# Moving taps, biases, a weight fold and attention steps between engines in a fused convolution, attention and expert kernel; the front dummy matmuls read a preset zero column

## The chip, the cores and the metric

One Trainium2 chip, 8 cores. Each core handles one image of the batch with its own copy of the program; the cores exchange nothing. The metric is device microseconds of the slowest core.

## What is computed

For each image (128 channels by 16 x 16 pixels) the reference computes:

```
x = x + conv_attention(groupnorm32(x))   # channel layernorm, q/k/v = dwconv3x3(conv1x1(.)),
                                         # q softmax over a head's 16 channels, k softmax over pixels,
                                         # ctx = k^T v, out = q ctx, silu, conv1x1
t = tokens(x)                            # 256 tokens x 128
t = t + window_attention(layernorm(t))   # 16 window tokens attend to themselves and 15 features each;
                                         # 240 features attend to 17 neighbours (zero padded) and
                                         # to their window token; out @ W_out + b_out
t = t + moe(layernorm(t))                # top 2 of 8 experts, 128 -> 512 -> 128, exact gelu
```

## The kernel before

Channels lie on the 128 partitions and the 256 pixels on the free axis, so every tile is 128 x 256. The order of the work on each engine is written out by hand: one block of code for each of SyncE, TensorE, ScalarE, GpSimd and VectorE, with semaphores between them. An engine runs its block in order, so what stands ahead of a waiting instruction delays what stands behind it.

**Front (to about 13 us).** VectorE fills constants (L907 to L911), among them `idle`, a zero tile of 128 x 256 that TensorE's dummy matmuls read (`keep_clock`, L409 to L412). Eleven dummies run first, then one behind the two group-mean matmuls (L418, L419), then three behind the group-variance matmul (L422). They write bank 7, which nobody reads then. The first real matmul, L418, needs the image's statistics (`mv`, L917), so the image's DMA. Then L427 centres, L433 gives the channel variance, and L436, L437 and L438 are the 1x1 convolutions of q, k and v. VectorE scales their results (L932, L934, L954), in the order q, k, v.

**Depthwise convolutions (13 to 20 us).** For q all nine taps are matmuls with diagonal matrices (L446, `depthwise`; 18 matmuls, two hardware passes each). For k all nine taps are VectorE instructions (`key_tap`, L937 to L951), in two chains: even taps add up in bank 1, odd ones in bank 4. For v six taps (two of the three image columns) are matmuls and the other three are VectorE's (`value_tap`, L968 to L977); their sum `v_part` is added by L466. ScalarE makes shifted copies of q and v (`side_copies`, L736, L737) and between them rounds expert weights to the high part of a split (`high_weights`, L717). GpSimd makes the low parts (`low_weights`, L866, 16 tiles).

**Fold.** Between the depthwise matmuls of q and v, TensorE multiplies two weight matrices by the centring matrix (L456, L457); ScalarE copies them out as `folded` (L745).

**Linear attention (20 to 26 us).** `ctx` (L476), `context` (L995), `lin` (L488), silu, then L491 and L492. VectorE makes `X1` with the output bias (L1000). Rank-1 matmuls put the value bias of the attention into bank 4 (`local_bias`, L481, four groups of keys, through `key_valid`) and into bank 7 (L505). Masks are preset into PSUM by identity matmuls (L485, L489, L502, L547).

**Window attention (26 to 41 us).** Local scores (L519), softmax of the features in two halves (`local_sum`, `local_reciprocal`, `local_divide`), window softmax, `owm` (L1050), window-token scores (L550), their maximum `negwmax` (L1057) and `wbias` (L1059), the exponential (L796), transposes of the local weights `sl` (L405 called from L552 and L559) copied out as `plT` by ScalarE (L794) and VectorE (L1062), window values (L555) copied out as `vw` by ScalarE (L798), `gout` (L801), local outputs (L573, in two halves of key groups for each of 4 positions r), their masking to heads `att_local` (L807, L1072), and the projections (L589 to L598).

**Experts (43 us to the end).** L602 and L626 are the two layers, three passes each over high and low parts; VectorE makes the low parts of the hidden tiles (L1104) and the weighted sums (L1111). The router runs beside the first experts on VectorE and GpSimd; its result goes through HBM and comes back as `share` (L391).

## Time and profile before

| | |
|---|---|
| median of 3 runs | 74.44 us (74.33 to 74.47) |
| profiled execution, its own time | 74.1 us |
| its slowest core, span from first to last instruction | 72.4 us |
| spans of the 8 cores | 71.3 to 72.4 us |
| PE, PEld busy | 87%, 76% |
| VectorE (DVE), ScalarE (ACT), GpSimd (POOL) busy | 62%, 65%, 52% |

The times below are us from the start of the slowest core's span (core 0) unless another core is named. PE is TensorE's matmuls, PEld its weight loads. A timeline row has start, duration, engine, line, operation, names, shape, count, and in brackets the idle time ahead of it with what ended it. Consecutive matmuls overlap in the records, because each record holds the drain of the array too.

### The profile page before, as it was taken

The numbers are of one execution on the slowest core, as the hardware profiler recorded it, in microseconds if no ns is written. First come the engines' busy times: TensorE is split into PE (matmuls) and PEld (weight loads), VectorE is DVE, ScalarE is ACT, GpSimd is POOL, SyncE is SP. The second block draws the span as 40 slices with busy tenths as digits, with TensorE's granted clock in tenths as the row PEclk, the third lists the DMA queues.
The fourth block names the chain that finished last, engine by engine and source line by source line (L and its number), as shares of the span: only waits on it lengthen the run. The fifth ranks groups of instructions, "written<-read, shape, count | busy, mean of one in ns | idle before, by whom it ended". The sixth has DMA issues, their size and how long they took to land.

```text
span 72.4 us, 1744 instructions; the slowest of 8 cores (71.3 to 72.4 us)
## 1 busy us (share of the span) xinstructions
PE 63.3 (87%) x630; PEld 54.9 (76%) x630; DVE 44.7 (62%) x122; ACT 47.0 (65%) x111; POOL 37.5 (52%) x55
## 2 busy tenths in 40 slices
PE   2969899999998999999589869999799999999900
PEld 2958578999976577777468539999699999999700
DVE  4034024799962048657955027897499679999970
ACT  3304259892779996776374987989657977978000
POOL 2915999999996733005800694037740027648100
PEclk9999999999999999999999999999999999999996
DMA  0976899999930000000000000000001474000002
GB/s 1 273 179 179 296 318 330 282 339 350 321 111 2 0 0 0 9 9 0 0 0 9 0 0 0 0 9 0 0 5 35 112 290 143 14 0 0 0 0 72
DMA packets 2780, 6.67 MB, mean 92 GB/s; under 512 B 450, under 2 KB 979, under 8 KB 2772
## 3 DMA queue, kind: packets, MB, share of 16 engines
q1 hardware_dynamic: 2480, 6.42, 28.0%
q10 hardware_dynamic: 292, 0.15, 0.8%
q8 instruction: 5, 0.08, 0.5%
q14 instruction: 3, 0.02, 0.1%
HBM read 6.43 MB, written 0.14 MB: 91 GB/s over the span
## 4 chain that ended last, share of the span: by engine, by line
PE 60%; DVE 14%; ACT 7%; issue 6%; DMA 4%; POOL 4%; DVEq 0%; ACTq 0%
PE bank L602 10%; PE bank L446 9%; PE bank L626 8%; DMA X<-in_x 4%; DVE hid_split_lo L1104 4%; DVE prod_y L1111 2%; PE bank L405 2%; PE bank L427 2%; PE bank L433 2%; PE bank L519 2%; DVE wbias L1059 2%; PE bank L481 1%; PE bank L573 1%; ACT w_split_hi L717 1%; ACT att_local L807 1%
## 5 line engine op out<-in xcount | busy, mean ns | idle before, releaser
L866 POOL TENSOR_TENSOR w_split_lo<-expert,w_split_hi 128x512 fp32r<-128x512 f32 x16 | 20.0, 1276 | 12.6 <-ACT w_split_hi L717 12.6
L824 ACT ACTIVATE hid<-bank,expert 128x256 f32<-128x256 f32 x32 | 13.6, 480 | 3.9 <-PE bank L602 3.9
L1104 DVE TENSOR_TENSOR hid_split_lo<-hid,hid_split_hi 128x512 fp32r<-128x512 f32 (+1 forms) x19 | 12.8, 692 | 0.3
L901 POOL TENSOR_TENSOR X<-X,prod_y 128x256 f32<-128x256 f32 x6 | 5.5, 919 | 8.4 <-DVE prod_y L1111 8.0
L602 PE MATMUL bank<-hs_split_hi,w_split_hi 128*128 128x256 f32 x32 | 9.0, 285 | 0.8 <-DVE hs_split_hi L1079 0.8
L717 ACT ACTIVATE w_split_hi<-expert 128x512 fp32r<-128x512 f32 x16 | 9.4, 623 | 0.0
L602 PE MATMUL bank<-hs_split_hi,w_split_lo 128*128 128x256 f32 x32 | 8.9, 280 | 0.0
L602 PE MATMUL bank<-hs_split_lo,w_split_hi 128*128 128x256 f32 x32 | 8.7, 283 | 0.0
L626 PE MATMUL bank<-hid_split_hi,w_split_hi 128*128 128x256 f32 x28 | 8.1, 288 | 0.0
L626 PE MATMUL bank<-hid_split_lo,w_split_hi 128*128 128x256 f32 x28 | 8.0, 287 | 0.0
L626 PE MATMUL bank<-hid_split_hi,w_split_lo 128*128 128x256 f32 x28 | 7.8, 279 | 0.0
L826 ACT ACTIVATE hid_split_hi<-bank,expert 128x256 fp32r<-128x256 f32 x14 | 6.9, 494 | 0.0
L602 PEld LDWEIGHTS bank<-hs_split_hi,w_split_hi 128*128 128x128 f32 x32 | 6.0, 188 | 1.1 <-POOL w_split_lo L866 1.1
L602 PEld LDWEIGHTS bank<-hs_split_hi,w_split_lo 128*128 128x128 f32 x32 | 6.0, 188 | 0.0
L602 PEld LDWEIGHTS bank<-hs_split_lo,w_split_hi 128*128 128x128 f32 x32 | 5.9, 188 | 0.0
L412 PE MATMUL bank<-idle 128*128 128x256 f32 x15 | 4.3, 446 | 1.4 <-DVE idle L908 1.4
L626 PEld LDWEIGHTS bank<-hid_split_lo,w_split_hi 128*128 128x128 f32 x28 | 5.3, 188 | 0.2
L626 PEld LDWEIGHTS bank<-hid_split_hi,w_split_hi 128*128 128x128 f32 x28 | 5.3, 188 | 0.1
L626 PEld LDWEIGHTS bank<-hid_split_hi,w_split_lo 128*128 128x128 f32 x28 | 5.3, 188 | 0.0
L1095 DVE CAST hid_split_hi<-hid 128x512 fp32r<-128x512 f32 (+1 forms) x11 | 4.5, 411 | 1.0 <-ACT hid L824 1.0
L412 PEld LDWEIGHTS bank<-idle 128*128 128x128 f32 x15 | 3.5, 329 | 1.4 <-DVE idle L908 1.4
L446 PEld LDWEIGHTS bank<-diag,q_side 128*128 128x128 f32 x36 | 4.4, 198 | 0.2
(248 smaller groups left out, 140.5 us busy)
## 6 DMA issues: line engine op xcount, KB each, us to landing
expert<-in_expert SPq DMA_DIRECT2D x8, 514.5 KB, 11.2
share<-comb_rows SPq DMA_DIRECT2D x4, 256.0 KB, 5.4
con<-in_const SPq DMA_DIRECT2D x1, 342.0 KB, 9.2
attn_w<-in_attn SPq DMA_DIRECT2D x1, 324.0 KB, 8.8
conv_w<-in_conv SPq DMA_DIRECT2D x1, 199.0 KB, 3.0
taps_w<-in_taps ACTq DMA_DIRECT2D x1, 137.0 KB, 3.3
X<-in_x SPq DMA_DIRECT2D x1, 128.0 KB, 3.1
out<-X SPq DMA_DIRECT2D x1, 128.0 KB, 1.7
```

What stands on the lines that cost most here:

```text
L405: t = transpose(dst[:, k * C:(k + 1) * C], tile(src, first + k), ident)
L412: mm(P[i], idle[:, 0:C], idle[:, :], start=True, stop=True)
L446: t = mm(tile(out, half), neighbours(sides[x], x, y, half), tile(diag[m], 3 * n + y), start=(n == 0 and half == 0 and y == 0), stop=(m == ...
L602: return mm(P[f], tile(w_split[e][0][a], f), hs_split[b][:, :], start=(a, b) == PASSES[0], stop=(a, b) == PASSES[-1])
L626: t = mm(P[FT + e % Y_BANKS], tile(w_split[e][1][a], f), hid_split[e % 2][b][:, f * PIX:(f + 1) * PIX], start=(f == 0 and (a, b) == PASSES ...
L717: S(w_split[e][layer][0][:, :], raw_weight(e, layer), ACT.Copy).then_inc(w_hi, 1)
L824: S(hid[e % 2][:, pixel], P[f], ACT.Gelu, bias=b1(e, f)).then_inc(gelu_done, 1)
L826: S(hid_split[e % 2][0][:, pixel], P[f], ACT.Gelu, bias=b1(e, f)).then_inc(gelu_hi, 1)
L866: G.tensor_tensor(w_split[e][layer][1][:, :], raw_weight(e, layer), w_split[e][layer][0][:, :].bitcast(F32), ALU.subtract).then_inc(w_read ...
L901: G.tensor_tensor(X2[:, :], X2[:, :], prod_y[e % Y_BANKS][:, :], ALU.add).then_inc(added, 1)
L1095: V.tensor_copy(hid_split[e % 2][0][:, part], hid[e % 2][:, part]).then_inc(hid_hi, 1)
L1104: V.tensor_tensor(low, hid[e % 2][:, part], high.bitcast(F32), ALU.subtract).then_inc(hid_lo, 1)
```

## The change

It has these parts; the diff stands below, cut to its core.

- Dummies: the tile `idle` and its memset go. A dummy reads a [C,1] zero constant, set before the blocks begin, broadcast over 128 columns as weights and over 256 as moving data. No wait stands ahead of the first. There are 15, 1 and 4 of them instead of 11, 1 and 3.
- Taps: key tap 1 goes from VectorE to ScalarE. Value taps outside the matmuls become four (2, 5, 8 and 6): the first is ScalarE's, the others VectorE's; the depthwise matmuls of v lose one tap (two matmuls).
- Order: the v convolution (L438) runs behind the first third of q's depthwise matmuls; VectorE does key taps 0, 2, 3, 4 ahead of v's scaling. ScalarE's weight roundings move: three instead of two ahead of v's copies' end, one instead of two behind `att_local`, and the last two inside the experts. GpSimd's last two tiles (instead of the last one) stand behind the router.
- Bias: keys that are real need no bias any more, as softmax weights add up to 1: `W_out^T bv + bo` is added to the feature columns of X1 (`value_bias`, one column more of `folded`), the window columns still get `bo`; the pads are corrected with `-bv` (`minus_pad`), needed for the first and last group alone. `local_bias` runs twice instead of four times.
- Fold: the two matmuls and two new one-column ones stand behind `ctx`; VectorE copies the result. The mask preset of bank 2 (L485) moves behind the bank-7 bias.
- Attention: the transposes of the first half of `sl` and two of the four window-value matmuls stand ahead of L550; `local_divide(1)` stands ahead of `negwmax`; `negwmax` goes to a column of bank 5 (PSUM) instead of SBUF; VectorE copies `vw`, ScalarE the second half of `plT`; the wait for `gout` stands ahead of the last position of the first half of local outputs alone.

```diff
-KEY_VALID = ((_FEATURE >= 0) & (_FEATURE < FEA)).astype(np.float32)[None, :]
+KEY_VALID = ((_FEATURE >= 0) & (_FEATURE < FEA)).astype(np.float32)[None, :] - 1.0
...
-        folded = sb("folded", C, 2 * C)
-        conv_out_c, wout_c = folded[:, 0:C], folded[:, C:]
+        folded = sb("folded", C, 2 * C + 1)
+        conv_out_c, wout_c, value_bias = folded[:, 0:C], folded[:, C:2 * C], folded[:, 2 * C:]
...
+        VALUE_TAPS = (2, 5, 8, 6)
...
@@ TensorE
+            zero = nc.const_aps.tensor(0.0, [C, 1], F32).bitcast(F32R)
+
             def keep_clock(i, count):
 
                 for _ in range(count):
-                    mm(P[i], idle[:, 0:C], idle[:, :], start=True, stop=True)
-
-            pe.wait_ge(idle_set, 1)
-            keep_clock(7, 11)
+                    mm(P[i], zero.broadcast_to([C, C]), zero.broadcast_to([C, PIX]), start=True, stop=True)
+
+            keep_clock(7, 15)
...
-            keep_clock(7, 3)
+            keep_clock(7, 4)
...
-            mm(P[7], tile(first_w, 2), xc[:, :], start=True, stop=True).then_inc(v_first, 1)
...
-                    for y in range(3):
+                    for y in range(3 if (m, n) != (1, 1) else 2):
...
                 t = depthwise(0, P[0], q_side, n)
+                if n == 0:
+                    mm(P[7], tile(first_w, 2), xc[:, :], start=True, stop=True).then_inc(v_first, 1)
             t.then_inc(qT_ready, 1)
-            pe.wait_ge(attn_in, 16)
-            mm(bank[3][:, 0:C], conv_out_w, center, start=True, stop=True)
-            mm(bank[3][:, C:2 * C], wout_t, center, start=True, stop=True).then_inc(fold_made, 1)
...
-            pe.wait_ge(vt_part, 3)
+            pe.wait_ge(vt_part, 4)
...
-            mm(P[2], ident, const("wmask"), start=True, stop=False)
+            pe.wait_ge(attn_in, 16)
+            mm(bank[2][:, 0:C], conv_out_w, center, start=True, stop=True)
+            mm(bank[2][:, C:2 * C], wout_t, center, start=True, stop=True)
+            mm(bank[2][:, 2 * C:2 * C + 1], wout, col("bv"), start=True, stop=False)
+            mm(bank[2][:, 2 * C:2 * C + 1], ident, col("bo"), start=False, stop=True).then_inc(fold_made, 1)
             pe.wait_ge(qc_copied, 1)
...
             local_bias(0)
-            local_bias(1)
+            local_bias(NG - 1)
...
-            pe.wait_ge(x1_ready, 1)
+            pe.wait_ge(x1_ready, 2)
             for k in range(TILES):
                 mm(bank[7][:, k * C:(k + 1) * C], ones[0:1, :], bv[:, :], start=(k == 0), stop=False, skip_group_check=True)
-            local_bias(2)
-            local_bias(3)
+            mm(P[2], ident, const("wmask"), start=True, stop=False)
...
+            pe.wait_ge(pl_ready, 1)
+            turn(bank[2], sl, NG // 2).then_inc(plT_ready, 1)
+
+            def window_values(first, last):
+                for g in range(first, last):
+                    t = mm(bank[4][:, g * C:(g + 1) * C], tile(hwin, g), av_w, start=False, stop=True, skip_group_check=True)
+                return t
+
+            pe.wait_ge(hwin_ready, 2)
+            window_values(0, NG // 2)
             pe.wait_ge(aqs_ready, 1)
             pe.wait_ge(owm_ready, 1)
             mm(bank[5][:, 0:FEA], owm[:, :], aqs[:, :], start=False, stop=True).then_inc(ws_ready, 1)
-            pe.wait_ge(pl_ready, 1)
-            turn(bank[2], sl, NG // 2).then_inc(plT_ready, 1)
-            pe.wait_ge(hwin_ready, 2)
-            for g in range(NG):
-                t = mm(bank[4][:, g * C:(g + 1) * C], tile(hwin, g), av_w, start=False, stop=True, skip_group_check=True)
-            t.then_inc(vw_proj, 1)
+            window_values(NG // 2, NG).then_inc(vw_proj, 1)
...
-            pe.wait_ge(gout_ready, 1)
             for r in range(GB):
+                if r == GB - 1:
+                    pe.wait_ge(gout_ready, 1)
                 local_outputs(r, 0)
...
@@ ScalarE
             high_weights(0, 1)
             side_copies(q_side, q_side_ready)
-            high_weights(1, 2)
+            act.wait_ge(taps_in, 16)
+            act.wait_ge(kpad_ready, 1)
+            S(pixels(P[4]), shifted(kpad, 1), ACT.Copy, scale=k_taps[:, 1:2]).then_inc(kt_odd, 1)
+            high_weights(1, 3)
             side_copies(v_side, v_side_ready)
-            high_weights(2, 6)
-            act.wait_ge(fold_made, 1)
-            S(folded[:, :], P[3], ACT.Copy).then_inc(fold_copied, 1)
+            act.wait_ge(v_side_ready, 3)
+            S(P[7], value_image(0), ACT.Copy, scale=value_weight(0)).then_inc(vt_part, 1)
+            high_weights(3, 6)
...
-            act.wait_ge(vw_proj, 1)
-            S(vw[:, :], bank[4][:, :], ACT.Copy).then_inc(vw_ready, 1)
+            act.wait_ge(plT_ready, 2)
+            S(plT[:, PIX:], bank[2][:, PIX:], ACT.Copy).then_inc(plT_copied, 1)
...
-            high_weights(12, 14)
+            high_weights(12, 13)
...
-            high_weights(14, 15)
+            high_weights(13, 14)
...
-                    if (e, f) == (1, FT - 1):
-                        high_weights(15, 16)
+                    if e in (1, 2) and f == FT - 1:
+                        high_weights(13 + e, 14 + e)
...
@@ GpSimd
-            low_weights(10, 2 * NE - 1)
+            low_weights(10, 2 * NE - 2)
...
-            low_weights(2 * NE - 1, 2 * NE)
+            low_weights(2 * NE - 2, 2 * NE)
...
@@ VectorE
-            V.memset(idle[:, :].bitcast(F32), 0.0).then_inc(idle_set, 1)
...
-                elif t == 1:
-                    V.tensor_scalar(pixels(P[4]), src, w, None, ALU.mult).then_inc(kt_odd, 1)
...
+            dve.wait_ge(kpad_ready, 1)
+            dve.wait_ge(taps_in, 16)
+            for t in (0, 2, 3, 4):
+                key_tap(t)
             dve.wait_ge(v_first, 1)
             V.tensor_tensor(side_image(v_side[1]), pixels(P[7]), pixels(rstd[:, :]), ALU.mult).then_inc(v_side_ready, 1)
-            dve.wait_ge(kpad_ready, 1)
-            dve.wait_ge(taps_in, 16)
-            for t in range(TAPS):
+            for t in range(5, TAPS):
                 key_tap(t)
...
-            value_tap(0)
             value_tap(1)
...
             value_tap(2)
+            value_tap(3)
...
+            dve.wait_ge(fold_made, 1)
+            V.tensor_copy(folded[:, :], bank[2][:, 0:2 * C + 1]).then_inc(fold_copied, 1)
...
-            V.scalar_tensor_tensor(X1[:, :], P[7], col("bo"), X[:, :], ALU.add, ALU.add).then_inc(x1_ready, 1)
+            dve.wait_ge(fold_copied, 1)
+            for part, bias in ((slice(0, NW), col("bo")), (slice(NW, PIX), value_bias)):
+                V.scalar_tensor_tensor(X1[:, part], P[7][:, part], bias, X[:, part], ALU.add, ALU.add).then_inc(x1_ready, 1)
...
+            local_divide(1)
...
-            V.tensor_reduce(negwmax[:, :], bank[5][:, 0:FEA], AX.X, ALU.max, negate=True).then_inc(ws_max, 1)
+            V.tensor_reduce(bank[5][:, FEA:FEA + 1], bank[5][:, 0:FEA], AX.X, ALU.max, negate=True).then_inc(ws_max, 1)
             dve.wait_ge(ws_max, 1)
-            V.tensor_tensor(wbias[:, :], negwmax[:, :], prec[:, :], ALU.mult).then_inc(ws_bias, 1)
-            local_divide(1)
-            dve.wait_ge(plT_ready, 2)
-            V.tensor_copy(plT[:, PIX:], bank[2][:, PIX:]).then_inc(plT_copied, 1)
+            V.tensor_tensor(wbias[:, :], bank[5][:, FEA:FEA + 1], prec[:, :], ALU.mult).then_inc(ws_bias, 1)
+            dve.wait_ge(vw_proj, 1)
+            V.tensor_copy(vw[:, :], bank[4][:, :]).then_inc(vw_ready, 1)
```

## Rows read from the trace of the kernel before

**Rows 1.** Spans and mean granted clock of the cores.
```profile
core 0: 72.4 us, clock 0.990
...
core 7: 71.3 us, clock 0.994
```

**Rows 2.** The chain of waits in order of time: start, us, what.
```profile
12.17 0.85 PE bank L438 x2
13.03 4.03 PE bank L446 x36
...
21.35 0.43 PE bank L472 x2
...
34.74 1.15 DVE wbias L1059
...
39.88 1.04 ACT w_split_hi L717 x2
```

**Rows 3.** Stretches: us, busy us of PE, PEld, DVE, ACT, POOL, then clock, DMA.
```profile
58.50:68.80 10.30, 10.30 (x83) 9.77 (x82) 10.13 (x18) 6.89 (x18) 5.51 (x6) 1.00 0.18 58
```

**Rows 4.** Timeline, 0.8 to 7.2 us.
```profile
0.89 0.17 DVE L907 MEMSET quarter<- 128x128 f32 x1 [0.89 <-PEq L1201]
...
1.38 2.72 PE L412 MATMUL bank<-idle 128*128 128x256 f32 x11 [1.38 <-DVE idle L908]
...
4.72 0.55 PE L418 MATMUL bank<-mv,off_group 128*128 128x1 f32 x2 [0.62 <-DVE mv L917]
...
6.20 0.99 PE L412 MATMUL bank<-idle 128*128 128x256 f32 x3
```

**Rows 5.** Timeline, 17.4 to 20.4 us: VectorE and ScalarE after the key taps.
```profile
17.45 0.41 DVE L963 TENSOR_REDUCE qmax<-bank 128x16 f32<-128x256 f32 x1
...
18.57 0.37 ACT L747 ACTIVATE bank<-bank 128x256 f32<-128x256 f32 x1 [0.65 <-DVE bank L967]
...
18.96 0.49 DVE L977 SCALAR_TENSOR_TENSOR bank<-v_side,conv_w,bank 128x256 f32<-128x256 f32 x1
...
19.35 0.42 DVE L982 TENSOR_REDUCE qsum<-bank 128x16 f32<-128x256 f32 x1
...
19.98 0.39 DVE L977 SCALAR_TENSOR_TENSOR v_part<-v_side,conv_w,bank 128x256 f32<-128x256 f32 x1
```

**Rows 6.** Timeline: the weight load of `lin`.
```profile
22.92 0.30 PEld L488 LDWEIGHTS bank<-qc,context 128*128 128x128 f32 x2 [0.57 <-issue]
```

**Rows 7.** Timeline: GpSimd's tiles around two VectorE instructions.
```profile
15.41 7.43 POOL L866 TENSOR_TENSOR w_split_lo<-expert,w_split_hi 128x512 fp32r<-128x512 f32 x6
...
20.28 0.42 DVE L987 TENSOR_TENSOR qn<-bank,qrec 128x256 f32<-128x256 f32 x1
...
33.40 2.48 POOL L866 TENSOR_TENSOR w_split_lo<-expert,w_split_hi 128x512 fp32r<-128x512 f32 x2 [5.62 <-ACT w_split_hi L717]
```

**Rows 8.** Timeline, 33.6 to 39.8 us: window attention.
```profile
33.62 0.64 PE L550 MATMUL bank<-aqs,owm 128*128 128x240 f32 x2
33.80 0.20 DVE L1031 RECIPROCAL lrec<-lsum 128x7 f32<-128x7 f32 x1
...
36.47 0.59 ACT L798 ACTIVATE vw<-bank 128x512 f32<-128x512 f32 x1
...
37.23 0.47 ACT L801 ACTIVATE gout<-bank,prec 128x256 f32<-128x256 f32 x1 [0.17 <-PE bank L561]
...
37.85 1.24 PE L573 MATMUL bank<-plT,vw 32*32 32x32 f32 x120 [0.28 <-ACT gout L801]
...
38.77 0.98 DVE L1072 TENSOR_SCALAR att_local<-bank,con 128x64 f32<-128x64 f32 x4 [1.05 <-PE bank L573]
```

**Rows 9.** Timeline, 51.9 to 59.1 us: GpSimd and VectorE in the experts.
```profile
51.95 1.28 POOL L866 TENSOR_TENSOR w_split_lo<-expert,w_split_hi 128x512 fp32r<-128x512 f32 x1
...
52.56 1.81 DVE L1104 TENSOR_TENSOR hid_split_lo<-hid,hid_split_hi 128x512 fp32r<-128x512 f32 x2
...
58.57 0.48 DVE L1111 SCALAR_TENSOR_TENSOR prod_y<-bank,expert,share 128x256 f32<-128x256 f32 x1 [0.52 <-DMA share<-comb_rows]
```

More of the change, by code:

```diff
@@ L181, in hybrid_kernel @@
         wn = sb("wn", C, PIX)
-        negwmax, wbias, wsum, wrec = (sb(n, C, 1) for n in ("negwmax", "wbias", "wsum", "wrec"))
+        wbias, wsum, wrec = (sb(n, C, 1) for n in ("wbias", "wsum", "wrec"))
         att_local = [sb(f"att_local{h2}", C, FEA) for h2 in range(2)]
@@ L291, in neighbours, with value_weight, value_image @@
             return t[:, at:at + C]
+        VALUE_TAPS = (2, 5, 8, 6)
+        def value_weight(i):
+            return v_taps[:, VALUE_TAPS[i]:VALUE_TAPS[i] + 1]
+        def value_image(i):
+            y, x = divmod(VALUE_TAPS[i], 3)
+            at = y * HW + x
+            return v_side[x][:, at:at + PIX]
         def padded(t):
@@ L479, in local_bias @@
             def local_bias(g):
-                mm(bank[4][:, g * C:(g + 1) * C], tile(key_valid, g), bv[:, :], start=(g == 0), stop=True, skip_group_check=True)
+                mm(bank[4][:, g * C:(g + 1) * C], tile(minus_pad, g), bv[:, :], start=(g == 0), stop=True, skip_group_check=True)
             pe.wait_ge(const_in, 16)
             pe.wait_ge(rows_in, 2 * 16)
-            mm(P[2], ident, const("wmask"), start=True, stop=False)
+            pe.wait_ge(attn_in, 16)
[3 more added lines that the diff above has]
+            mm(bank[2][:, 2 * C:2 * C + 1], ident, col("bo"), start=False, stop=True).then_inc(fold_made, 1)
             pe.wait_ge(qc_copied, 1)
```

22 lines of the change are left out of this document (8 added, 14 removed).

## The prediction

> **What bounds the kernel now.** I read the spans of the cores first: they end within 1.1 us of each other, at a granted clock of 0.99, so no core or die is disturbed and core 0, the slowest, may stand for all [rows 1]. Next the chain of waits, to see which wait ends last in each stage [rows 2]. In the front it runs through the statistics and four products of TensorE, then the last of them (L438) and the depthwise sums; the two passes of L438 take 0.85 us, the equally shaped L472 later 0.43, so TensorE is on the lower of its levels (1.2 GHz) until about 13 us and on the upper (2.4 GHz) from there. In the window attention a one-column multiplication, `wbias`, stands in the chain with 1.15 us, and two roundings of expert weights with 1.04. Last the stretches: from 58.5 to 68.8 us TensorE is busy for 10.30 us and VectorE for 10.13 of 10.30 [rows 3]. There is no slack there, so what is won ahead of the experts reaches the end, and what they lose may too.
>
> **Front.** Eleven dummies take 2.72 us and three take 0.99, so one more costs (2.72 - 0.99) / 8 = 0.216 us, and fifteen take 2.72 + 4 x 0.216 = 3.58 [rows 4]. Today the first waits for the memset, until 1.38; without a wait TensorE can start about when VectorE does, at 0.89, so the row ends at 4.47. Core 0 has its statistics at about 4.6 and starts L418 at 4.72: nothing lost or won. A core whose image lands sooner waits for the end of the row, so until 4.5 at most, still ahead of core 0; it was not the slowest [rows 1] and does not become so. The extra dummy behind L422 (0.216) lies in the wait for ScalarE. Front: 0. Bounds: -0.1 (the room behind the row) and +0.2 (all of the extra dummy).
>
> **Taps and fold.** `qmax` starts at 17.45 though the depthwise sums of q end at 13.03 + 4.03 = 17.06; the key taps are the late ones [rows 2, 5]. One tap less on VectorE (0.39, the step from 18.96 to 19.35) and the idle time ahead of v's scaling, now filled with taps, bring k ahead of these sums; with L438 inside them, as much TensorE work as ahead of them, `qmax` starts at 17.15, 0.30 earlier. So does the exponential: 18.27, done at 18.64. `qsum` stood behind two value taps until 19.35; one of them is ScalarE's now, and it starts at 18.68. The last tap of today starts 0.63 behind `qsum`; what stands there now starts at 19.31, and a fourth follows that has to wait for it (0.49 and 0.04 for the semaphore): 19.84 against 19.98. TensorE needs `v_part` next, and waits for it. I take -0.15. Bounds: 0 (the fourth tap eats everything) and -0.45, the four passes of L446 that TensorE saves at 4.03 / 36 = 0.112 each, if it were the bound. ScalarE takes over two taps but loses the copy of the fold, and its roundings yield to what waits.
>
> The fold stands behind `ctx` now, where TensorE waits for `context`. Room: 0.57 idle ahead of the weights of `lin` [rows 6] and 0.43 of the mask preset that moves on (shape of L472), 1.00 in all. Need: two products of half that width, 0.43 together, and two one-column products, at most 0.55 (L418 and its drain on the lower level take that for one). Against 1.00 that is 0.98: 0, with bounds of 0 and +0.2. VectorE's copy of it lies between `context` and `xc2`, where it is idle while silu runs. The preset takes the place of two rank-1 biases. X1 in two parts needs some 0.2 us more; VectorE then waits for ScalarE's rstd anyway. 0.
>
> **Attention.** `wbias` has two inputs in SBUF; it starts at 34.74 beside a GpSimd tile and ends at 35.89, when that tile ends (33.40 + 2.48 = 35.88). `qn`, with one input in PSUM, took its normal 0.42 amid six such tiles [rows 2, 7]. With `negwmax` in PSUM I expect the latter: 0.2, the length of the small reciprocal L1031. L550 comes later: two transposes and two window values stand ahead of it, six passes of 0.112 = 0.67, part of them in time in which TensorE waits for `owm` today. I take +0.45, as the reciprocal row shows VectorE past `owm` at 33.80 only: L550's result at 33.62 + 0.64 + 0.45 = 34.7, `negwmax` to 35.15, `wbias` to 35.35. The exponential starts at 35.37 instead of 35.93. `local_divide(1)` follows the reciprocal at 34.04, off the path [rows 8]. VectorE's copy of `vw` starts at 35.35; ScalarE needs 0.59 for it, VectorE 0.42 for half the width, so about 0.7: local outputs start at 36.1 instead of 37.85. The last position of the first half waits for `gout`: the exponential (0.54 to the next), `plT` (0.38) and `gout` (0.47) end at 36.8. Two eighths of L573's 1.24 are left until the first position is complete, 0.31, and the step to VectorE is 0.14 (38.77 less 37.85 less five eighths): `att_local` at 37.25 instead of 38.77. **-1.52.** Bounds: -0.94 (`wbias` blocked as today) and -1.75 (`gout` not in the way). One rounding less behind `att_local` takes 0.52 of the 1.04 off ScalarE, but the square then waits for the last projection: -0.15, bounds 0 and -0.52.
>
> **Experts.** GpSimd has two tiles behind the router, not one. Beside the one of today (51.95 to 53.23) the pair of L1104 took 1.81 us [rows 9], much of the first one's time being the wait for that tile: it began at 52.56 and could not end before 53.23. The second tile can hold the second L1104 for up to 1.25 us more, and TensorE waits for it. But VectorE later idles 0.52 us for the DMA of `share`, at 58.57, and catches up there. I take +0.1, near the end that this wait stands for; bounds 0 and +1.25. By the Trainium skill (SBUF — State Buffer, Who interferes with whom) the pair of ports is an exclusive lock held for a whole instruction, and the other engine stands still; by it the sum would have the +1.25 inside the experts, and the end would be as in the third rival.
>
> **Sum.** 0 - 0.15 - 1.52 - 0.15 + 0.1 = -1.72. The profiled execution took 74.1 us by its own time, 1.7 above its span, and would take 72.4; the median of the runs, 74.44, stands 0.34 above it. So **72.7 us**. Differences within 0.2% (0.15 us) are what a measurement of this kernel cannot tell from none.
>
> **Rivals.**
> 1. The longer row of dummies raises the clock earlier, on every core. L427 and L433 lie wholly in the path and would give back 0.42 each; L436 and L437 partly lie beside ScalarE, 0.4 for both; then VectorE's taps bind. -1.25: **71.4 us**. For it: the row is 3.6 us long instead of 2.7 and meets the real matmuls without a gap. Against it: after today's fifteen dummies L438 still takes 0.85, and the slowest of eight cores decides. 0.12. The Trainium skill (TensorE: Matmul & The Clock Gate, What's actually happening) says that the half clock is the default and sustained activity releases it; by that the dummies do work for their time, and this rival comes true.
> 2. Slower: a broadcast column is read at half pace. A dummy takes 0.43; the row lasts until 0.89 + 0.5 + 15 x 0.43 = 7.8 and L418 comes 3.1 us late, the five others add 0.5. +3.6 - 1.7: **76.3 us**. It decides from 0.35 us a dummy. Against it: only the pattern changes, not the count of columns; no row shows such a read. 0.04.
> 3. The second GpSimd tile holds VectorE and TensorE, and the end gets it whole: +1.15, **73.9 us**. For it: both engines are full at the end [rows 3]. Against it: the wait for `share`. 0.08.
> 4. The change does not do what it is written for: `wbias` is blocked although one input is in PSUM, since `prec` still is in SBUF. The exponential starts at 35.93 and all behind it is 0.58 later than in the sum: **73.3 us**. Against it: `qn` reads SBUF too. 0.05.
>
> The forecast keeps 0.70, and 0.01 is left for no change.
>
> **Range and chances.** 71.4 to 73.4 us: the bounds of the forecast's terms (all low: -0.1 - 0.45 - 1.75 - 0.52 = -2.82, so 71.6; all high, with -1.52 kept in the attention, as its other bound is the fourth rival: 0.2 + 0.2 - 1.52 + 0.1 = -1.02, so 73.4), the fourth rival and half of the first; the third, the second and the other half of the first, 0.18, stay out. Faster by over 0.2%: 0.70 + 0.12 + 0.08 + 0.05 - 0.01 for a stack of small losses = 0.94; the same 0.02; slower 0.04.
>
> **What would show it.** Dummies start near 0.9 and step by 0.216; L438 still at 0.85 for two passes, or not (first rival). `wbias` at 0.2 in place of 1.15; L573 from about 36.0; `att_local` on VectorE near 37.1 (37.25 less the 0.15 won before it). In the experts a second L1104 of over 1 us beside GpSimd's last tile, and no gap on TensorE at the end of it. I am wrong if the dummies step by more than 0.3, if `wbias` stays near 1.1, or if what is won at `att_local` does not stand at the end.

## The result, and the profile after

Changed kernel 73.25 us (73.12 to 73.40), kernel before 74.42 on the same chip: ratio 0.984, 95% interval 0.982 to 0.987. The forecast was 72.7 with 71.4 to 73.4; of the 1.72 us that it counted, 1.17 came. The profiled execution took 73.17 us by its own time (before: 74.1), and its slowest core is core 6 with 71.5 us.

To see where that went I cut the span at five events on each core: the starts of VectorE's `xs` (the front's statistics are done), `context`, `att_local` and `hs_split_hi`, and the end of the last X. One slowest core against another mixes in when its image landed, so an ordinary core stands beside it.

| stage, us | before core 0 | after core 6 | difference | before core 3 | after core 3 | difference | forecast |
|---|---|---|---|---|---|---|---|
| start to `xs` | 5.74 | 5.23 | -0.51 | 5.35 | 5.41 | +0.06 | 0 |
| to `context` | 16.71 | 17.25 | +0.54 | 16.65 | 16.75 | +0.10 | -0.15 |
| to `att_local` | 16.32 | 14.76 | -1.56 | 16.34 | 14.76 | -1.58 | -1.52 |
| to `hs_split_hi` | 4.16 | 4.01 | -0.15 | 4.16 | 4.01 | -0.15 | -0.15 |
| to the end of X | 27.32 | 27.98 | +0.66 | 26.90 | 28.04 | +1.14 | +0.1 |
| to the span's end | 2.13 | 2.23 | +0.10 | 2.15 | 2.19 | +0.04 | |

The slowest core's differences add up to -0.92, as the two own times do (-0.93); the ordinary core's add up to -0.39 only. The means over the eight cores stand between: -0.09, -0.07, -1.56, -0.15, +0.97 and +0.06, together -0.84. The median's gain is 0.24 larger because the profiled execution of before stood 0.32 under its median and that of the changed kernel 0.08 under its own. The attention is as forecast. The experts, and less so the front, are not.

Spans and granted clocks (compare [rows 1]):
```profile
core 1: 70.2 us, clock 0.973
...
core 6: 71.5 us, clock 1.000
```

**Attention**, VectorE's timeline on core 6 (start, duration; against [rows 2, 8]), then ScalarE's `gout`, TensorE's local outputs and GpSimd's tile:
```profile
34.74 0.42 DVE L1076 TENSOR_REDUCE bank<-bank 128x1 f32<-128x240 f32 x1 [0.23 <-PE bank L571]
35.19 0.16 DVE L1078 TENSOR_TENSOR wbias<-bank,prec 128x1 f32<-128x1 f32 x1
35.26 0.68 DVE L1080 COPY vw<-bank 128x512 f32<-128x512 f32 x1
...
37.24 0.98 DVE L1090 TENSOR_SCALAR att_local<-bank,con 128x64 f32<-128x64 f32 x4 [0.52 <-PE bank L589]
```
```profile
36.18 0.47 ACT L821 ACTIVATE gout<-bank,prec 128x256 f32<-128x256 f32 x1
```
```profile
36.17 1.39 PE L589 MATMUL bank<-plT,vw 32*32 32x32 f32 x120
```
```profile
33.47 2.52 POOL L886 TENSOR_TENSOR w_split_lo<-expert,w_split_hi 128x512 fp32r<-128x512 f32 x2 [5.64 <-ACT w_split_hi L734]
```
`wbias` takes 0.16 us inside GpSimd's tiles (33.47 to 35.99), where it took 1.15 before. The outputs (L589) start at 36.17 (forecast 36.1), run while `gout` is still being copied (done at 36.65), and `att_local` follows at 37.24 (37.25 less 0.15 forecast, on a core whose front is not earlier).

**Experts**, core 6: GpSimd and VectorE on the timeline, then TensorE (against [rows 9]):
```profile
50.25 2.98 POOL L886 TENSOR_TENSOR w_split_lo<-expert,w_split_hi 128x512 fp32r<-128x512 f32 x2
...
50.87 2.91 DVE L1122 TENSOR_TENSOR hid_split_lo<-hid,hid_split_hi 128x512 fp32r<-128x512 f32 x2
...
52.90 0.28 PE L643 MATMUL bank<-hid_split_lo,w_split_hi 128*128 128x256 f32 x1
53.93 0.35 PE L643 MATMUL bank<-hid_split_hi,w_split_hi 128*128 128x256 f32 x1 [0.75 <-DVE hid_split_lo L1122]
54.12 0.28 PE L643 MATMUL bank<-hid_split_hi,w_split_lo 128*128 128x256 f32 x1
```
The pair of low parts took 1.81 us beside one tile; beside two it takes 2.91 and ends at 53.78, 0.55 behind the second tile. TensorE, gapless there before, stands still for 0.75. All eight cores have this gap (0.74 to 0.76). The printed idle time counts from the end of the last record, and records overlap: from start to start it is 1.03 us and then 0.19, where a step is 0.12. So the gap costs 0.98 us.

A second, smaller loss is in the chain of waits, where twelve passes of an expert layer form one row. Before:
```profile
55.56 1.40 PE bank L602 x12
56.96 1.40 PE bank L626 x12
58.36 1.40 PE bank L602 x12
```
and after:
```profile
56.32 1.44 PE bank L643 x12
57.76 1.44 PE bank L619 x12
59.20 1.44 PE bank L643 x12
```
0.117 us from pass to pass became 0.120 (0.1167 on seven cores and 0.1178 on the eighth before, 0.1200 on all eight after), at a granted clock of 1.00 in both. From the gap to the last pass that is 112 x 0.0033 = 0.37 us. The 128-column passes of the depthwise sums kept their 0.112.

**Front**, TensorE's timeline of core 6 and, below, of core 1 (against [rows 4]; L437 here was L427 in the kernel before, L454 was L446 there):
```profile
0.83 3.54 PE L423 MATMUL bank<-const-float32-0.0 128*128 128x256 f32 x15 [0.83 <-PEq L1219]
4.21 0.56 PE L428 MATMUL bank<-mv,off_group 128*128 128x1 f32 x2
...
5.69 1.20 PE L423 MATMUL bank<-const-float32-0.0 128*128 128x256 f32 x4
7.00 1.19 PE L437 MATMUL bank<-xs,scaled_center 128*128 128x256 f32 x2
...
11.58 2.58 PE L454 MATMUL bank<-diag,q_side 128*128 128x128 f32 x12
```
```profile
5.64 0.69 PE L423 MATMUL bank<-const-float32-0.0 128*128 128x256 f32 x4
6.96 0.67 PE L437 MATMUL bank<-xs,scaled_center 128*128 128x256 f32 x2 [0.62 <-ACT scaled_center L743]
...
9.01 1.06 PE L446 MATMUL bank<-xc,first_w 128*128 128x256 f32 x2
```
The stretches of core 1 (busy of PE, PEld, DVE, ACT, POOL, then granted clock) say the same:
```profile
5.00:8.40 3.40, 2.43 (x14) 1.85 (x15) 0.99 (x4) 1.60 (x5) 2.67 (x8) 1.00 0.76 236
8.40:11.70 3.30, 3.30 (x10) 2.29 (x10) 1.31 (x4) 2.35 (x7) 3.30 (x5) 0.50 0.95 318
11.90:13.60 1.70, 1.70 (x16) 1.65 (x15) 1.54 (x5) 1.13 (x3) 1.70 (x4) 1.00 1.10 315
```
On core 6 the pair L437 takes 1.19 us and the first q sums (L454) still run partly at half speed: the trace's clock record has the rise to 2.4 GHz at 13.7. On core 1 the pair takes 0.67: this core was on the upper level by 5.0, dropped at 8.4 and rose again at 11.8. The printed clock is of use only behind the first rise; ahead of it the durations tell the level. In the kernel before, this pair took 1.19 on every core.

### The profile page after: what moved, and what is told of

Read it like the earlier page. It is cut to its first block, busy times and chain, and to the rows that moved or that the text cites. A ratio compares the mean times of both kernels' runs of the same rounds, so it can differ in the third digit from the quotient of the medians.

```text
span 71.5 us, 1750 instructions; the slowest of 8 cores (70.2 to 71.5 us)
## 1 busy us (share of the span) xinstructions
PE 63.8 (89%) x631; PEld 56.3 (79%) x631; DVE 45.3 (63%) x122; ACT 47.4 (66%) x112; POOL 38.2 (53%) x55
## 4 chain that ended last, share of the span: by engine, by line
PE 66%; DVE 18%; issue 5%; POOL 4%; ACT 3%; DVEq 0%
PE bank L619 9%; PE bank L643 7%; DVE hid_split_lo L1122 7%; PE bank L454 7%; PE bank L423 7%; DVE prod_y L1129 2%; PE bank L589 2%; PE bank L437 2%; PE bank L443 2%; PE bank L530 2%; PE bank L414 1%; DVE hid_split_hi L1113 1%; PE bank L564 1%; PE bank L446 1%; PE bank L447 1%
## 5 line engine op out<-in xcount | busy, mean ns | idle before, releaser
L886 POOL TENSOR_TENSOR w_split_lo<-expert,w_split_hi 128x512 fp32r<-128x512 f32 x16 | 20.5, 1305 | 11.6 <-ACT w_split_hi L734 11.6
L1122 DVE TENSOR_TENSOR hid_split_lo<-hid,hid_split_hi 128x512 fp32r<-128x512 f32 (+1 forms) x19 | 13.8, 749 | 0.2
L423 PE MATMUL bank<-const-float32-0.0 128*128 128x256 f32 x20 | 5.3, 442 | 0.8 <-PEq L1219 0.8
L454 PEld LDWEIGHTS bank<-diag,q_side 128*128 128x128 f32 x36 | 5.3, 230 | 0.7 <-POOL diag L877 0.6
L454 PE MATMUL bank<-diag,q_side 128*128 128x128 f32 x36 | 5.4, 316 | 0.0
```

Source lines behind the costliest of these rows:

```text
L423: mm(P[i], zero.broadcast_to([C, C]), zero.broadcast_to([C, PIX]), start=True, stop=True)
L454: t = mm(tile(out, half), neighbours(sides[x], x, y, half), tile(diag[m], 3 * n + y), start=(n == 0 and half == 0 and y == 0), stop=(m == ...
L886: G.tensor_tensor(w_split[e][layer][1][:, :], raw_weight(e, layer), w_split[e][layer][0][:, :].bitcast(F32), ALU.subtract).then_inc(w_read ...
L1122: V.tensor_tensor(low, hid[e % 2][:, part], high.bitcast(F32), ALU.subtract).then_inc(hid_lo, 1)
```

## The experiments

Twelve kernels, each timed beside the kernel before on the same chip. Medians of one kernel taken on different chips differ by a few tenths, so the ratios to before are compared; the changed kernel's is 0.984 (0.982 to 0.987).

**e1: tile 14 in front of the router again.** GpSimd has one tile behind the router instead of two, as before; ScalarE rounds this tile's high part earlier too, behind the third rstd.
```diff
             rsqrt(2, rstd3, P[4])
+            high_weights(14, 15)
...
-            low_weights(10, 2 * NE - 2)
+            low_weights(10, 2 * NE - 1)
-            low_weights(2 * NE - 2, 2 * NE)
+            low_weights(2 * NE - 1, 2 * NE)
```


> The changed kernel with one thing back: GpSimd makes the low part of the last but one weight tile ahead of the router and only the last one behind it; ScalarE makes its high part between the third rstd and the table load, so it is ready. Theory A (the two GpSimd tiles behind the router hold the pair of L1122, 2.91 us for the two instructions against 1.81 before, and TensorE stands for 0.9 us at 53.6): the pair is back near 1.8, the 0.9 us gap of TensorE is gone, from hs_split_hi to the last X it takes 26.5 to 26.9 us instead of 27.6, and the median falls by 0.7 to 1.0, to about 72.4, less 0.1 for the later table load. Theory B (the end is bound by share and VectorE's full queue, the gap is absorbed): the gap goes but the median stays within 0.2 of 73.25.

Measured: 72.44 us, ratio 0.976 (0.970 to 0.982). On every core the gap of 0.75 is gone, and the stretch from `hs_split_hi` to the last X is 27.0 to 27.4 instead of 28.0. Core 3:
```profile
50.23 1.27 POOL L887 TENSOR_TENSOR w_split_lo<-expert,w_split_hi 128x512 fp32r<-128x512 f32 x1
...
50.85 1.81 DVE L1123 TENSOR_TENSOR hid_split_lo<-hid,hid_split_hi 128x512 fp32r<-128x512 f32 x2
```
With one tile the pair takes 1.81 again, to the digit of [rows 9]. The second tile is the cause of the gap. Its price in the stage is 0.97 us on the five cores that read 27.0; by the ratios it is 0.6 us of the whole time (by the medians 0.8), and the two intervals just touch.

**e2: both tiles behind VectorE's pair.** GpSimd waits until the pair is made.
```diff
+            pool.wait_ge(hid_lo, made_before(low_pieces, 3, 0))
             low_weights(2 * NE - 2, 2 * NE)
```


> The changed kernel; GpSimd waits until VectorE has written the low parts of the third expert's hidden tiles before it makes its last two weight tiles. Theory A: the pair of L1122 takes 1.3 us, neither tile being beside it, the 0.9 us gap is gone; but the tiles now lie beside the next expert's rounding and pair, which TensorE needs 2.8 us later. If those have that much room, the median falls by 0.7 to 1.1, to 72.2 to 72.5; if not, a smaller gap stands one expert later and the gain is 0.3 to 0.6. Theory B: the median stays within 0.2 of 73.25.

Measured: 72.61 us, ratio 0.979 (0.973 to 0.986). Core 7:
```profile
50.90 1.27 DVE L1123 TENSOR_TENSOR hid_split_lo<-hid,hid_split_hi 128x512 fp32r<-128x512 f32 x2
52.25 2.72 POOL L886 TENSOR_TENSOR w_split_lo<-expert,w_split_hi 128x512 fp32r<-128x512 f32 x2 [1.93 <-DVE hid_split_lo L1123]
53.86 2.26 DVE L1123 TENSOR_TENSOR hid_split_lo<-hid,hid_split_hi 128x512 fp32r<-128x512 f32 x2
...
55.66 0.35 PE L643 MATMUL bank<-hid_split_hi,w_split_hi 128*128 128x256 f32 x1 [0.28 <-DVE hid_split_lo L1123]
```
Alone the pair takes 1.27; now the tiles hold the next pair (2.26), and a gap of 0.28 comes back (0.56 from start to start). The lock moves with the tile. The same pair has 1.27, 1.81 and 2.91 us beside none, one and two tiles. The Trainium skill (SBUF — State Buffer, Who interferes with whom) calls the pair of ports that VectorE shares with GpSimd an exclusive lock; the three numbers agree with it.

**e3: `negwmax` in SBUF again.**
```diff
-            V.tensor_reduce(bank[5][:, FEA:FEA + 1], bank[5][:, 0:FEA], AX.X, ALU.max, negate=True)
+            V.tensor_reduce(negwmax[:, :], bank[5][:, 0:FEA], AX.X, ALU.max, negate=True)
-            V.tensor_tensor(wbias[:, :], bank[5][:, FEA:FEA + 1], prec[:, :], ALU.mult)
+            V.tensor_tensor(wbias[:, :], negwmax[:, :], prec[:, :], ALU.mult)
```


> The changed kernel with negwmax in SBUF again, order as changed. Theory A (a VectorE instruction with both inputs in SBUF waits for the GpSimd tile beside it): wbias starts at about 35.2 and lasts until that tile ends at 36.0, so 0.8 instead of 0.16; the copy of vw behind it on VectorE starts 0.7 later, local outputs start at 36.8, att_local 0.5 to 0.7 later; median plus 0.5 to 0.7, 73.75 to 73.95. Rival (the gain is that of the order alone, the place of negwmax does nothing): wbias stays at 0.16 to 0.2 and the median within 0.15 of 73.25.

Measured: 73.88 us, ratio 0.995 (0.991 to 0.998). Core 0:
```profile
33.43 2.52 POOL L886 TENSOR_TENSOR w_split_lo<-expert,w_split_hi 128x512 fp32r<-128x512 f32 x2 [5.64 <-ACT w_split_hi L734]
...
35.14 0.83 DVE L1078 TENSOR_TENSOR wbias<-negwmax,prec 128x1 f32<-128x1 f32 x1
35.89 0.68 DVE L1080 COPY vw<-bank 128x512 f32<-128x512 f32 x1
...
37.87 0.79 DVE L1090 TENSOR_SCALAR att_local<-bank,con 128x64 f32<-128x64 f32 x3 [0.52 <-PE bank L589]
```
`wbias` ends at 35.97, with the tile (35.95), and `context` to `att_local` is 15.42 us instead of 14.76. One operand's place is worth 0.66 us of the 1.56.

This run shows a second thing. The passes of the experts are back at 0.117 us on seven cores (0.118 on the eighth), with the gap still there:
```profile
56.87 1.40 PE bank L643 x12
58.27 1.40 PE bank L619 x12
```
The order of all work is that of the changed kernel. Besides the operand of two VectorE instructions, done before the experts begin, only the one-column tile `negwmax` is new, and it is declared between the split weights and the tiles `hs_split` and `hid_split`.

**e7: the wait for `gout` ahead of all positions.**
```diff
+            pe.wait_ge(gout_ready, 1)
             for r in range(GB):
-                if r == GB - 1:
-                    pe.wait_ge(gout_ready, 1)
                 local_outputs(r, 0)
```


> The wait for gout stands again ahead of all eight positions of the first half of the local outputs. The prediction put gout's end at 36.8 and att_local at 37.25 against a start of the outputs at 36.1; in the changed kernel's trace the outputs start at 36.17 and gout is copied 36.18 to 36.65, att_local follows at 37.24. If the placement of the wait is what the change gains here: outputs start at about 36.7, att_local at 37.7, 0.4 to 0.5 us later, median 73.7, ratio 0.990. If gout is early enough anyway: no difference, 73.25.

Measured: 73.76 us, ratio 0.994 (0.991 to 0.997). Core 0:
```profile
36.23 1.24 PE L589 MATMUL bank<-plT,vw 32*32 32x32 f32 x120 [0.56 <-ACT gout L820]
37.16 0.98 DVE L1089 TENSOR_SCALAR att_local<-bank,con 128x64 f32<-128x64 f32 x4 [1.01 <-PE bank L589]
```
TensorE waits 0.56 for `gout`, and `context` to `att_local` is 15.25: +0.49. With e3 that leaves 1.56 - 0.66 - 0.49 = 0.41 us for the rest of the reordering, if the parts add; no run took both out.

**e8: key tap 1 on VectorE again.**
```diff
-            S(pixels(P[4]), shifted(kpad, 1), ACT.Copy, scale=k_taps[:, 1:2]).then_inc(kt_odd, 1)
+                elif t == 1:
+                    V.tensor_scalar(pixels(P[4]), src, w, None, ALU.mult).then_inc(kt_odd, 1)
-            for t in (0, 2, 3, 4):
+            for t in range(5):
```


> Key tap 1 goes back from ScalarE to VectorE, in front of v's scaling. Theory A (the forecast's step for the taps): VectorE has 0.39 us more work before k, so k comes 0.3 us or more later, qmax too, and v_part and the median with it, but v_part was bound by VectorE's row of taps, so nearly all of 0.3: 73.5, ratio 0.988. Theory B: the tap fills a wait of VectorE for the first product of v, TensorE's sums stay the bound, nothing changes: 73.25.

Measured: 73.75 us, ratio 0.990 (0.983 to 0.997); the interval overlaps that of the changed kernel, so the median decides nothing. The traces do, if the clock's rise is counted from each core's own `xs`, as the image lands at different times. `xs` to `v_part` is 14.50 us on core 5, whose clock rose 8.1 us behind `xs`, and 14.45 on core 2 of e1, with the front of the changed kernel and a rise 8.0 behind `xs`. No later; this supports theory B.

**e11: the value taps of before.** Three on VectorE, the fourth on TensorE.
```diff
-                    for y in range(3 if (m, n) != (1, 1) else 2):
+                    for y in range(3):
-        VALUE_TAPS = (2, 5, 8, 6)
+        VALUE_TAPS = (2, 5, 8)
-            S(P[7], value_image(0), ACT.Copy, scale=value_weight(0)).then_inc(vt_part, 1)
+            V.tensor_scalar(P[7], value_image(0), value_weight(0), None, ALU.mult).then_inc(vt_part, 1)
```


> The changed kernel with the value taps of before: all three on VectorE, the fourth (tap 6) on TensorE again as two more depthwise passes of each half. The key tap and v's scaling stay as changed; e8 showed that the key tap alone is worth nothing (v_part 14.51 behind xs at a rise at 13.6, as before it). Forecast's step: the taps together give 0.15 to the end, so without them 73.4, ratio 0.986. Rival: VectorE is free of one tap's 0.49 us but has another ahead of the exponential's sum, TensorE has 0.45 us more; on a core that rises late TensorE is what binds and loses, 73.5 or more; if VectorE's row binds, it is no worse or 0.1 better, 73.15 to 73.25.

Measured: 73.13 us, ratio 0.979 (0.973 to 0.985), which overlaps the changed kernel's interval. `xs` to `context` is 16.66, 16.74 and 16.82 us on three cores that rose 7.6, 7.7 and 7.9 us behind `xs`; with the moved taps it is 16.85 at 7.7 (core 2 of the changed kernel) and 16.98 at 7.9 (core 1 of e4). At a like clock the value taps of before are about 0.15 us faster: the move costs that.

**e4: the dummies of before**, read from a zeroed tile behind its memset, 11, 1 and 3.
```diff
-            keep_clock(7, 15)
+            pe.wait_ge(idle_set, 1)
+            keep_clock(7, 11)
-            keep_clock(7, 4)
+            keep_clock(7, 3)
```


> The changed kernel with the dummies of before: idle tile, memset on VectorE, a wait, 11, 1 and 3 of them. Theory A (the dummies bring nothing on the slowest core, whose image comes last): first real matmul of the slowest core within 0.1 of 4.6, no core above the lower level of the clock before 11.5 us, median within 0.15 of 73.25. Rival (the longer row raises the clock on some cores early, as on core 1 from 4.96 to 8.38 and on core 0 from 10.26 in the changed kernel, and that is worth something in the slowest core): median 0.2 to 0.5 higher, 73.45 to 73.75.

Measured: 73.41 us, ratio 0.987 (0.979 to 0.994).

**e12: no dummies at all.**
```diff
-            keep_clock(7, 15)
-            keep_clock(7, 1)
-            keep_clock(7, 4)
```


> The changed kernel without any of the twenty dummies. If the dummies bring nothing but the chance of an early clock on some cores: all cores rise at 12 to 13.7 us as with the old row (e4), first real product at 4.16 to 4.6 as the image lands, median 73.4, ratio 0.987. If they also keep the clock's rise from coming later still (TensorE would then be idle until 4.2 us and lightly used until 8): the rise comes later than 13.7 on some cores, every pass of the depthwise sums until then costs double, k's and q's sums end 0.5 to 1 us later, median 74 or more, ratio 0.995 or more.

Measured: 73.28 us, ratio 0.984 (0.979 to 0.988). Twenty, fifteen or no dummies: the median can't tell them apart. The traces can. An L437 on the upper level, at least in part (0.67 to 0.97 us instead of 1.19), stands on none of the 24 cores with the old row or none (before, e4, e12), and on 26 of the 64 with the longer row (the changed kernel and e1, e2, e3, e5, e7, e8, e11). Such a core ends early (68.4 us in e1 against 70.8 for its slowest), but the time is that of the slowest, and one core without it is nearly always there. In e12 two cores rose only at 14.1 and 14.4, as its first expectation did not allow. But their images were late (`xs` at 5.94 and 6.20), and with the row of fifteen a core with a late image rose for good at 14.6 (core 2 of e8, `xs` at 6.29). From `xs` to `context` the two took 17.08, and core 6 of the changed kernel 17.25; so no run shows that leaving out the dummies delays the rise.

**e6: eight dummies more**, spread so that TensorE has less idle time up to the variance product.
```diff
-            keep_clock(7, 15)
+            keep_clock(7, 18)
-            keep_clock(7, 1)
+            keep_clock(7, 2)
-            keep_clock(7, 4)
+            keep_clock(7, 6)
+            keep_clock(7, 2)
             pe.wait_ge(filled, 4)
```


> Eighteen dummies ahead of the first product in place of fifteen, two and six in place of one and four behind the statistics, two more ahead of the variance product: eight more in all. Theory A (rival 1 of the prediction, fed by what was seen: on one to five of eight cores of each run with the longer row the upper clock came at 3.7 to 5.0 us, with the old row on none): TensorE kept busier gets the upper clock before 6 us on every core and keeps it; then the key k is ready at about 15 instead of 16.7 us on the slowest core even though the first real product is 0.3 to 0.7 later, and the median is about 1 us lower than the changed kernel's, 72.3, ratio 0.971. Theory B (it is left to chance how a core's windows fall, more dummies do not settle it): some cores still rise at 12 to 13.7 us, these decide, and they carry the longer row (up to 0.7 us) and up to 0.9 us of the dummies behind: 73.9 to 74.8, ratio 0.993 to 1.005.

Measured: 72.77 us, ratio 0.981 (0.976 to 0.986): between the two theories, and with an interval that overlaps the changed kernel's. By their L437 six of eight cores were on the upper level by then; by the clock record they rose at 3.9 to 6.1, the two others at 9.7 and 10.3, and none fell back. Core 0:
```profile
5.82 0.33 PE L432 MATMUL bank<-gspread,group 128*128 128x1 f32 x2
6.01 0.92 PE L423 MATMUL bank<-const-float32-0.0 128*128 128x256 f32 x6
7.33 0.67 PE L437 MATMUL bank<-xs,scaled_center 128*128 128x256 f32 x2 [0.40 <-ACT scaled_center L744]
```
The key is ready at 15.0 there, and at 16.7 on core 6 of the changed kernel; on the slowest core of e6 (rise at 10.3) at 16.3. The clock is paid for by the row: the first real product stands at 4.80, the row's end, on six cores. By the Trainium skill (TensorE: Matmul & The Clock Gate, What's actually happening) sustained activity releases the upper clock; with more of it the rise did come earlier, on most cores and not on all.

**e10: the kernel before with denser dummies** (16, 2, 6 and 2).
```diff
-            keep_clock(7, 11)
+            keep_clock(7, 16)
-            keep_clock(7, 1)
+            keep_clock(7, 2)
-            keep_clock(7, 3)
+            keep_clock(7, 6)
+            keep_clock(7, 2)
             pe.wait_ge(filled, 4)
```


> The kernel before with denser dummies: sixteen (from 1.38 us, behind the memset as before, so that the row ends at about 4.8 as in e6), two, six and two. It asks whether the early clock paid without the change of the taps. In the kernel before v_part came 14.23 to 14.24 us behind xs on three cores whose clock rose at 12.9, 13.2 and 13.5, so its front was set by VectorE's row of taps whatever the clock; in the changed kernel it came 14.67 us behind on a core that rose at 13.7, 14.18 at 12.8, 13.1 at 5.0. Theory A: the changed taps are what makes the clock worth something; here v_part stays 13.7 or more behind xs, and the median is 0 to 0.5 us under that of before, ratio 0.993 to 1.0. Theory B: the clock pays in the same way in both kernels, and this one is about 0.5 to 1.2 us faster than before, ratio 0.984 to 0.993, v_part about 13 us behind xs.

Measured: 73.75 us, ratio 0.991 (0.988 to 0.995): theory B. On four of the five early cores `v_part` comes 12.1 to 12.4 us behind `xs`; on the three cores that rose at 10.4 to 11.0 it comes 13.4 to 13.6 behind. So VectorE's row of taps did not set the front of the kernel before on its own; the early clock pays in both kernels.

**e5: e1, and its last tile behind VectorE's pair.**
```diff
+            pool.wait_ge(hid_lo, made_before(low_pieces, 3, 0))
             low_weights(2 * NE - 1, 2 * NE)
```


> The previous experiment e1 (tile 14 in front of the router again) took out the 0.75 us gap of TensorE, but its last GpSimd tile still runs beside VectorE's pair of low parts on two of the cores by what its stretch from hs_split_hi to the last X shows (27.25 and 27.39 us on cores 2 and 3, 27.04 on the others). Here that last tile also waits for VectorE's pair. If the lock is all that is left of it: the pair takes some 1.7 us without overlap with GpSimd, the stretch is 27.0 us or less on every core, and the median is 0.1 to 0.2 under e1's 72.44, so 72.3, ratio 0.972. If the last tile's lateness costs more than the lock did (it is due for expert 3's second layer, and in e2 a new gap of 0.28 us stood on every core): 72.6 or more.

Measured: 72.64 us, ratio 0.978 (0.971 to 0.984). No gain on e1, and the stretch is not 27.0 on every core: 27.38, 27.04, 27.74 and 27.76 on cores 4 to 7. It is not the lock but `share`. Core 7's weighing:
```profile
56.34 0.48 DVE L1131 SCALAR_TENSOR_TENSOR prod_y<-bank,expert,share 128x256 f32<-128x256 f32 x1 [0.92 <-DMA share<-comb_rows]
```
On core 5, which waits for nothing there, the stretch is 27.04. Core 4 waits 0.53 for it and cores 6 and 7 wait 0.9, in the order of their stretches; in the kernel before, waits of 0.37 to 0.52 us go with 27.15 to 27.32 instead of 26.9. What the faster experts reach earlier is a transfer that sometimes has not landed.

**e9: e1 and denser dummies together**, with sixteen in the row; the rest of the edit is that of e1 and e6.
```diff
-            keep_clock(7, 15)
+            keep_clock(7, 16)
...
```


> e1's order of the expert weights (tile 14 in front of the router) and e6's denser dummies, with the row cut from eighteen to sixteen, since with eighteen the first real product stood at 4.80 us on six of eight cores, which is the end of the row. Alone they gave 72.44 (ratio 0.976) and 72.77 (0.981) against 73.25 (0.984) of the changed kernel: 0.8 and 0.5 us. If the two gains lie in different stages and simply add: 71.9 to 72.0, ratio 0.967. If the shorter row leaves cores that get the upper clock only at 12 us or later: such cores decide and only e1's gain is left, 72.4, ratio 0.975.

Measured: 72.33 us, ratio 0.970 (0.965 to 0.976). The best of all, 2.1 us under the kernel before, but short of the sum: by ratio 0.5% under e1, within the intervals. Two groups of the trace tell where some of it went, core 0 and core 7, the weighing with its idle time:
```profile
L1131 DVE SCALAR_TENSOR_TENSOR prod_y<-bank,expert,share 128x256 f32<-128x256 f32 x8 | 3.8, 475 | 0.2 <-DMA share<-comb_rows 0.2
```
```profile
L1131 DVE SCALAR_TENSOR_TENSOR prod_y<-bank,expert,share 128x256 f32<-128x256 f32 x8 | 3.8, 476 | 0.9 <-DMA share<-comb_rows 0.9
```
Core 0 has 27.05 us from `hs_split_hi` to the last X, core 7 has 27.70. And three of eight cores rose only at 9.2 to 10.1 us, and a fourth fell back and rose again at 10.7 (the slowest, core 4, rose at 10.1, with an image that landed 1.3 us later than core 0's).

## Why the prediction was right, and where it was not

**Attention, right in mechanism and size.** -1.56 against -1.52. `wbias` 0.16 (0.2 forecast), the outputs' start and `att_local` within 0.1 us. e3 shows that the operand's place gives 0.66 of it, e7 that the late wait for `gout` gives 0.49; the remaining 0.41, the reordering, was taken out by no run. The fourth rival (0.58 for a blocked `wbias`) did not occur, and e3 puts its price at 0.66. Behind `att_local`: -0.15 as forecast, on every core; no run took the moved rounding out alone.

**Experts, the step that failed.** The term was +0.1 with a bound of +1.25, and it measured +0.66 on the slowest cores and +1.14 on an ordinary one. The mechanism had been named, the second tile that holds the second L1104, and priced in the third rival, which was held to be 8% likely; it came true beside the forecast's gains. By its own signs the prediction was wrong here: it expected no gap on TensorE at the end of the second tile, and what is won at `att_local` was to stand at the end, but these 0.66 and 1.14 us of it were lost again. The argument against the rival was that VectorE idles 0.52 for `share` and catches up. That was wrong twice. A VectorE that catches up does not give TensorE its time back, and TensorE has no idle time until the end [rows 3]. And the wait for `share` was itself a cost on core 0 (27.32 us with 0.52 of it, 26.90 on core 3 without any). In the changed kernel no core waits more than 0.24 for `share`, and all eight take 28.0; hence only +0.66 on the slowest. On the ordinary core the gap is 0.98 and the slower passes are 0.37; the last pass and the sums behind it, where the kernel before waited too, give 0.2 back: 1.14. With the gap gone (e1, e9) 27.04 stays, 0.14 over before.

The slower passes (0.120 for 0.117) were not in any term. e4 has the old dummies and 0.120, e10 has the new ones in the kernel before and 0.117, so dummies and clock are not the cause, nor is GpSimd's order (e1, e2). e3 rules out the order of the work as well: it has the changed order and 0.117. In the kernel before, in e10 and in e3 the tile `negwmax` is declared between the split weights and the tiles of the expert layers, and the passes take 0.117; in the changed kernel and the ten other runs it is not, and they take 0.120. That points to where these tiles lie relative to each other, one column apart. The traces hold no addresses, and no run moved the tiles alone, so the reason stays open.

**Taps and fold, a second miss.** -0.15 was forecast. How much came depends on when a core's clock rose, counted from `xs`:

| rise behind `xs`, us | `xs` to `context`, kernel before and e10 | changed kernel, e4 and e6 |
|---|---|---|
| ahead of `xs` by 0.3 to 0.6 | 14.62 to 14.87 (e10) | 15.05 to 15.13 (e6) |
| 4.6 | 15.92, 15.93 (e10) | 16.36 (e6) |
| 7.2 | 16.71 (before, core 0) | 16.64 (core 7) |
| 7.8 | 16.72 (before, core 5) | 16.92 (e4, core 4) |
| 8.5 | no core | 17.25 (core 6) |

At 7.2 the change gains 0.07; at 7.8 it loses 0.2 and at an early clock about 0.4. Between 7.0 and 7.9 the kernel before takes 16.65 to 16.75 whatever the rise, which points to VectorE's taps as its bound there; the changed kernel loses half a microsecond for each microsecond that the rise comes later, which points to TensorE. `k` did come earlier (`xs` to `k` 11.38 before and 10.90 changed, at 7.2). But `v_part` follows `k` by 3.17 instead of 2.86, as the fourth tap stands on VectorE, and is itself 0.48 long for 0.39. By e8 the key tap is worth nothing, by e11 the value taps cost 0.15. What makes the rest of the loss at an early clock was not tested; the moved v convolution is in it. The fold cost nothing, as forecast: the weights' product `lin` starts 0.51 us behind `context` instead of 0.50.

**Dummies.** Broadcast column at full pace: 3.54 us for fifteen, so the second rival is out. The first (clock earlier on every core, 71.4) happened on one core of the profiled execution; its reservation, that the slowest of eight decides, held. Where the clock does come early and stays, it is worth more than the 1.25 of that rival: in e10 the cores that rose ahead of `xs` take 14.62 to 15.05 us to `context` instead of 16.7. That each core's rise may differ from run to run was not in the forecast, which took it as all or nothing. e10 shows that a row that reaches more cores gains (ratio 0.991, all of the interval under 1); for e6 only the traces show it.

So the sum on the slowest cores is 0.03 - 1.56 - 0.15 + 0.66 + 0.10 = -0.92 where -1.72 was forecast; of the 0.80 between them the experts are 0.56, the front with taps and fold 0.18, the tail 0.10, and the attention is 0.04 better. Some of that closeness is luck. The kernel before had its share of the experts' loss already, on its slowest core, in the wait for `share`; over all cores the experts lost 0.97. And core 6 had its image 0.51 earlier than core 0 before, but its clock's rise 1.3 later behind `xs`, which happen to cancel. The range's upper end, 73.4, counted the experts with +0.1 and left their own bound of +1.25 out; the stage used most of that bound, and the time lies 0.15 inside the range.

## What to carry to other kernels

When two engines share a port, count whole instructions: an operation that one tile delayed by 0.5 us waits 1.6 for two back to back; put the tile where the other engine reads PSUM or is idle. Slack on one engine covers a loss only if the engine that sets the end is the one that has it: a stall of a full TensorE went to the end undiminished (0.98 us there, 0.97 at the last X, by e1), though VectorE had half a microsecond to spare in the kernel before. Price a stall from start to start, not by the printed idle time. Compare fronts at a like clock, with the rise counted from the core's own first data. A gain that comes on some cores only is not in the time of the slowest one; look at every core, and judge a remedy by the share of cores that it reaches.

## What the runs showed of the hardware

- With the row of fifteen the granted clock of 29 of 64 cores went up at 3.7 to 5.1 us and on 26 of these down again at 7.1 to 8.5; three kept it to the end. With denser dummies 23 of 24 cores never fell back once risen, and the latest rise was at 11.0 us, against 14.6 with the row of fifteen and 14.4 without any, both on cores with a late image.
- A column of zeros broadcast to 128 columns of weights and 256 of moving data costs TensorE 0.213 us a product on the lower level of the clock; a real tile of zeros costs 0.216.
- An operand in PSUM let a one-column product on VectorE through in 0.16 us beside a GpSimd tile that held the same product with SBUF operands for 0.83, until the tile ended.
- Passes of one shape at one clock differ by nearly 3% between builds of nearly the same kernel (0.1167 and 0.1200 us), and 0.1178 on one or two cores of the faster builds; one more tile of one column, declared between weights and moving data, went with the faster pace (e3).
